# Attention on one Trainium2 chip: rows grouped in chunks of 64, the last key block of each item halved

**Profile.** How to read it: one execution, slowest core, us unless ns; L and a number is a source line. 1 busy time by engine, 2 the same in 40 slices (tenths; PEclk the granted TensorE clock), 3 DMA queues, 4 the chain that set the end, 5 groups by cost and what they waited for, 6 DMA issues and landing times.

```text
span 1898.8 us, 29411 instructions; the slowest of 8 cores (1892.2 to 1898.8 us)
## 1 busy us (share of the span) xinstructions
PE 1815.4 (96%) x10896; PEld 950.2 (50%) x10896; DVE 871.3 (46%) x1737; ACT 681.4 (36%) x988; POOL 112.4 (6%) x118
## 2 busy tenths in 40 slices
PE   2889999999999999999989999999999999999999
PEld 2666555555555555555544444444444444444444
DVE  4655377777777777777784221222122122122210
ACT  1343477777777777777773000000000000000000
POOL 2333000000000000000000000000000000000000
PEclk9899999999999999999989999999999999999999
DMA  9875322122122122122216765565566556655620
GB/s 261 247 229 136 65 46 36 33 46 45 23 46 45 24 46 46 23 46 46 38 31 119 153 129 102 110 136 114 103 124 133 102 107 134 116 103 121 135 67 22
DMA packets 30522, 174.94 MB, mean 92 GB/s; under 512 B 3504, under 2 KB 7600, under 8 KB 15792
## 3 DMA queue, kind: packets, MB, share of 16 engines
q0 software_dynamic: 14112, 102.80, 32.9%
q1 hardware_dynamic: 16272, 70.26, 10.8%
HBM read 259.06 MB, written 16.78 MB: 145 GB/s over the span
## 4 chain that ended last, share of the span: by engine, by line
PE 90%; issue 3%; DVE 3%; DMA 2%; ACT 1%; POOL 1%; DVEq 0%; SPq 0%; ACTq 0%; POOLq 0%
PE psE L722 23%; PE psE L688 23%; PE psQ L570 20%; PE psV L683 7%; PE psT L665 6%; PE psS L651 6%; PE psKV L609 3%; DMA xblk<-x 2%; PE psV L570 2%; PE psT L586 1%; DVE lnst L367 1%; DVE qat L410 1%; ACT pt L546 1%; POOL xn_tm L325 1%; DVE sb L427 1%
## 5 line engine op out<-in xcount | busy, mean ns | idle before, releaser
L570 PE MATMUL psQ<-xnt,wqs 128*128 128x512 bf16 x1888 | 447.8, 379 | 12.1 <-DVE qat L410 12.1
L688 PE MATMUL psE<-xnt,wit 128*128 128x512 bf16 x2048 | 450.5, 380 | 1.0 <-DVE wit L453 1.0
L722 PE MATMUL psE<-qat,wot 128*128 128x512 bf16 x2048 | 447.1, 379 | 0.0
L546 ACT COPY pt<-psT 128x1024 bf16<-128x1024 bf16 (+5 forms) x384 | 292.7, 797 | 141.9 <-PE psT L665 141.8
L535 ACT ACTIVATE pb<-sb,mx 128x2048 bf16<-128x2048 f32 (+7 forms) x256 | 322.2, 1259 | 49.4 <-DVE mx L427 48.2
L722 PEld LDWEIGHTS psE<-qat,wot 128*128 128x128 bf16 x2048 | 200.1, 98 | 241.9
L427 DVE CUSTOM_DVE_ANT_0 sb<-psS,rel_s 128x1024 f32<-128x1024 f32 (+3 forms) x256 | 261.4, 1021 | 130.1 <-PE psS L651 112.6
L688 PEld LDWEIGHTS psE<-xnt,wit 128*128 128x128 bf16 x2048 | 200.3, 98 | 239.7 <-issue 2.0
L480 DVE SCALAR_TENSOR_TENSOR wit<-wit,sct 128x4096 bf16<-128x4096 bf16 x31 | 137.2, 4424 | 338.8 <-DMA wit<-wqi 338.8
L570 PEld LDWEIGHTS psQ<-xnt,wqs 128*128 128x128 bf16 x1888 | 173.8, 98 | 180.7 <-issue 15.4
L489 DVE TENSOR_TENSOR xo<-psE,xo 128x512 f32<-128x512 f32 x64 | 41.2, 685 | 355.4 <-PE psE L688 355.4
(11 more groups left out here) (44 smaller groups left out, 589.4 us busy)
## 6 DMA issues: line engine op xcount, KB each, us to landing
xblk<-x SPq DMA_DIRECT2D x16, 2048.0 KB, 13.5
wqs<-wq POOLq DMA_DIRECT2D x32, 1024.0 KB, 9.9
wit<-wqi POOLq DMA_DIRECT2D x32, 1024.0 KB, 11.7
wot<-wo POOLq DMA_DIRECT2D x32, 1024.0 KB, 19.1
xo<-xT SPq DMA_DIRECT2D x32, 512.0 KB, 18.8
out<-xo SPq DMA_DIRECT2D x32, 512.0 KB, 14.8
wkvb<-wkv POOLq DMA_DIRECT2D x1, 2048.0 KB, 25.4
sct<-scales SPq DMA_DIRECT2D x32, 64.0 KB, 16.8
```

Of the source, the lines that this page charges most:

```text
L546: e.copy(bass.AP(pt, c0, [[18 * 512, 128], [512, b - a], [1, 128]]), psT[:, i % 2 * 1024:i % 2 * 1024 + (b - a) * 128].rearrange("p (i c) ...
L570: ins = e.matmul(q_bank(i)[:], wqs[:, w0:w0 + 128], xnt[:, dt * 1024 + qc * 512:dt * 1024 + (qc + 1) * 512], start=(dt == 0), stop=(dt == 31))
L688: return e.matmul(e_bank(ob, half), wit[ob % 3][:, dt * 128:(dt + 1) * 128], xnt[:, dt * 1024 + half * 512:dt * 1024 + (half + 1) * 512], ...
L722: ins = e.matmul(e_bank(ob, half), wot[ob % 4][:, h * 128:(h + 1) * 128], qat[:, h * 1024 + half * 512:h * 1024 + (half + 1) * 512], start ...
```

**Starting point.**

| what | value |
|---|---|
| median of 3 runs | 1901.57 us (1900.94 to 1902.2) |
| time of the profiled execution | 1900.36 us |
| its span, slowest core | 1898.8 us |
| spans of the eight cores | 1892.2 to 1898.8 us |
| granted TensorE clock, mean by core | 0.991 to 0.995 |
| TensorE (PE) busy | 1815.4 us, 96% |
| weight loads (PEld) busy | 950.2 us, 50% |
| VectorE (DVE) busy | 871.3 us, 46% |
| ScalarE (ACT) busy | 681.4 us, 36% |

**Reference program.**

```python
xn = layernorm(x)                                  # x: 4 x 2048 x 4096, float32
q  = (xn @ Wq).reshape(B, S, 32, 128)
k, v = split(xn @ Wkv)                             # one key/value head of 128 for all 32 query heads
scores = einsum('bqhd,bkd->bhqk', q, k) * 128**-0.5 + slope[h] * (pos_k - pos_q)
probs  = softmax(where(pos_k <= pos_q, scores, -inf))
attn   = einsum('bhqk,bkd->bqhd', probs, v).reshape(B, S, 4096) @ Wo
W      = (w_q - 128) * scales                      # w_q: 4096 x 4096 integers, one scale per 32 columns
out    = x + attn + xn @ W.T
```

**Modification.** Rows are assigned to cores in chunks of 64. Of each 256 rows, half 0 owns the chunks 0 and 3 and half 1 the chunks 1 and 2, so that the second 64 queries of an item can use its last key block and the first 64 cannot. The transpose of that last block takes only the partitions 64 to 127 of the probabilities and writes 64 columns, and the V products of the odd key blocks leave out the 64 query columns that don't use them. Scores, bias, exponential and normalisation keep their sizes. For the query blocks 0 to 3 a second, rolled identity swaps the two halves of the transposed columns; the eviction of their V result swaps them back. Keys and values are stored by chunk, for which the V eviction of a row block is split in two and the K eviction is strided.

```diff
+OWN = ((0, 3), (1, 2))
+OTHER = ((2, 1), (3, 0))
...
+def load_rows(half):
+
+    return np.concatenate([rows_of(key_region(t), (OWN if t < 8 else OTHER)[half]) for t in range(NT)])
...
 kv_evict(t):
-                e.tensor_copy(vt[:, s * 128:(s + 1) * 128], psKV[:, k0 + 128:k0 + 256]).then_inc(ke_ok, 1)
+                lo0, hi0 = (r, r + 128) if t < 8 else (r + 128, r)
+                e.tensor_copy(vt[0:64, lo0:lo0 + 128], psKV[0:64, k0 + 128:k0 + 256])
+                e.tensor_copy(vt[64:128, hi0:hi0 + 128], psKV[64:128, k0 + 128:k0 + 256]).then_inc(ke_ok, 1)
...
 kt_evict(t):
-                e.tensor_copy(kt[:, s * 128:(s + 1) * 128], psKT[:, t % 2 * 128:(t % 2 + 1) * 128]).then_inc(kte_ok, 1)
+                e.tensor_copy(bass.AP(kt, k0, [[2048, 128], [step, 2], [1, 64]]),
+                              psKT[:, t % 2 * 128:(t % 2 + 1) * 128].rearrange("p (i c) -> p i c", c=64)
+                              ).then_inc(kte_ok, 1)
...
 av_evict(i):
-                e.tensor_copy(qat[:, q0:q0 + 512], psV[:]).then_inc(ao_ok, 1)
+                if lo:
+                    e.tensor_copy(bass.AP(qat, q0 + 64, [[NH * 1024, 128], [128, 4], [-64, 2], [1, 64]]),
+                                  psV[:].rearrange("p (i s c) -> p i s c", s=2, c=64)).then_inc(ao_ok, 1)
+                else:
+                    e.tensor_copy(qat[:, q0:q0 + 512], psV[:]).then_inc(ao_ok, 1)
...
 p_transposes(g):
-                        ins = e.transpose(psT[:, gid % 2 * 1024 + i * 128:gid % 2 * 1024 + (i + 1) * 128],
-                                          p_slice(g, n)[:, kb * 128:(kb + 1) * 128], ident[:])
+                        t0 = gid % 2 * 1024 + i * 128
+                        p = p_slice(g, n)[:, kb * 128:(kb + 1) * 128]
+                        if kb < 2 * j + 1:
+                            ins = e.transpose(psT[:, t0:t0 + 128], p, ident if j >= 4 else swapped)
+                        elif j >= 4:
+                            ins = e.transpose(psT[:, t0 + 64:t0 + 128], p[64:128], ident[64:128, 64:128])
+                        else:
+                            ins = e.transpose(psT[:, t0:t0 + 64], p[64:128], ident[64:128, 64:128])
...
 by_v(i):
-                        w = (4 - kb // 2) * 128
+                        w = (4 - kb // 2) * 128 - kb % 2 * 64
                         rhs, o0 = pt[:, (17 - kb) * 512:(17 - kb) * 512 + w], 0
                     else:
-                        o0 = max(0, kb // 2 - 4) * 128
+                        o0 = max(0, kb // 2 - 4) * 128 + (kb % 2 * 64 if kb >= 8 else 0)
                         rhs, w = pt[:, kb * 512 + o0:(kb + 1) * 512], 512 - o0
```

More of the change, by code:

```diff
@@ L48, in j_at, with key_region, rows_of @@
     return 3 - p if p < 4 else p
[L51 to L57, removed]
+def key_region(t):
+    return j_at(t) if t < 8 else t - 8
+OWN = ((0, 3), (1, 2))
+OTHER = ((2, 1), (3, 0))
+def rows_of(region, chunks):
+    return np.concatenate([region * 256 + c * 64 + np.arange(64) for c in chunks])
+def load_rows(half):
+    return np.concatenate([rows_of(key_region(t), (OWN if t < 8 else OTHER)[half]) for t in range(NT)])
 ORDER = [7, 0, 6, 1, 5, 2, 4, 3]
@@ L131, in build_rel @@
     out = np.zeros((128, 2048), dtype=np.float64)
[L132 to L136, removed]
+    own, oth = rows_of(0, OWN[half]), rows_of(0, OTHER[half])
+    key = np.concatenate([own[:64], oth[64:], oth[:64], own[64:]])
+    for r in range(8):
+        k = (r - 7) * 256 + key[None, :] - own[:, None]
+        out[:, r * 256:(r + 1) * 256] = np.where(k <= 0, k, -1e30)
     return out.astype(np.float32)
@@ L162, in build_nc @@
     scales_d = nc.dram_tensor("scales", [128, D], F32, kind="ExternalInput").ap()
-    ident_d = nc.dram_tensor("ident", [128, 128], F32, kind="ExternalInput").ap()
+    ident_d = nc.dram_tensor("ident", [128, 256], F32, kind="ExternalInput").ap()
     rel_d = nc.dram_tensor("rel", [128, 2048], F32, kind="ExternalInput").ap()
@@ L190, in build_nc @@
           at("xo2", [128, 1024], F32, offset=O_KT)]
-    ident = at("ident_s", [128, 128], BF16, offset=O_SM)
+    ident2 = at("ident_s", [128, 256], BF16, offset=O_SM + 2432)
+    ident = ident2[:, 0:128]
+    swapped = ident2[:, 128:256]
     sct = at("sct", [128, 3 * 128], F32, offset=O_SM + 256)
@@ L313, in gpsimd_program @@
         def gpsimd_program(e):
-            e.dma_start(out=ident[:], in_=ident_d).then_inc(ident_ld, 16)
+            e.dma_start(out=ident2[:], in_=ident_d).then_inc(ident_ld, 16)
             def wq_load(h):
@@ L387, in kv_evict @@
                 k0 = t % 2 * 512
-                s = key_slot(t)
+                r = key_region(t) * 256
                 e.tensor_copy(knat[:, t % 2 * 128:(t % 2 + 1) * 128], psKV[:, k0:k0 + 128])
-                e.tensor_copy(vt[:, s * 128:(s + 1) * 128], psKV[:, k0 + 128:k0 + 256]).then_inc(ke_ok, 1)
+                lo0, hi0 = (r, r + 128) if t < 8 else (r + 128, r)
+                e.tensor_copy(vt[0:64, lo0:lo0 + 128], psKV[0:64, k0 + 128:k0 + 256])
+                e.tensor_copy(vt[64:128, hi0:hi0 + 128], psKV[64:128, k0 + 128:k0 + 256]).then_inc(ke_ok, 1)
             def kt_evict(t):
-                s = key_slot(t)
+                r = key_region(t) * 256
+                k0, step = (r, 192) if t < 8 else (r + 128, -64)
                 e.wait_ge(kt_ok, t + 1)
-                e.tensor_copy(kt[:, s * 128:(s + 1) * 128], psKT[:, t % 2 * 128:(t % 2 + 1) * 128]).then_inc(kte_ok, 1)
+                e.tensor_copy(bass.AP(kt, k0, [[2048, 128], [step, 2], [1, 64]]),
+                              psKT[:, t % 2 * 128:(t % 2 + 1) * 128].rearrange("p (i c) -> p i c", c=64)
+                              ).then_inc(kte_ok, 1)
             ln_stats(0)
@@ L586, in x_transposes @@
                     ins = e.transpose(psT[:, gid % 2 * 1024 + i * 128:gid % 2 * 1024 + (i + 1) * 128],
-                                      xn_tm[:, x0:x0 + 128], ident[:])
+                                      xn_tm[:, x0:x0 + 128], ident)
                 ins.then_inc(tr_ok, 1)
@@ L594, in k_transpose @@
                 e.transpose(psKT[:, t % 2 * 128:(t % 2 + 1) * 128], knat[:, t % 2 * 128:(t % 2 + 1) * 128],
-                            ident[:]).then_inc(kt_ok, 1)
+                            ident).then_inc(kt_ok, 1)
             def kv_product(t, d0, d1):
@@ L769 @@
         b, half = c // 2, c % 2
-        perm = np.concatenate([np.arange(t * 128, (t + 1) * 128) for t in load_blocks(half)])
+        perm = load_rows(half)
         in_maps.append({
@@ L774 @@
             "wq": wq, "wkv": wkv, "wo": wo, "wqi": wqi, "scales": scales,
-            "ident": np.eye(128, dtype=np.float32),
+            "ident": np.concatenate([np.eye(128), np.roll(np.eye(128), 64, axis=1)], axis=1).astype(np.float32),
             "rel": build_rel(half),
@@ L784 @@
         oc = np.asarray(res.results[c]["out"], dtype=np.float32)
-        for i, t in enumerate(load_blocks(half)[:8]):
-            out[b, t * 128:(t + 1) * 128, :] = oc[:, i * 128:(i + 1) * 128].T
+        out[b, load_rows(half)[:1024], :] = oc.T
     return out
```

**Estimate beforehand.** The prediction took TensorE to bound the attention stage, with slack on VectorE and ScalarE. From 1901.6 us, less 13.8 for columns, plus 84 for tile changes, less 9 absorbed by waits, it forecast 1963 us, range 1888 to 1992 us.

**After the run.** New time over old: 1.0144, so slower.

The changed kernel takes 1929.95 us (median of 4 runs, 1929.77 to 1930.2) against 1901.88 us before: 28.1 us more, ratio 1.0144 with a 95% interval of 1.0111 to 1.0176. It is slower. One of the 4 runs of before, at 2011.54 us, was in a slower state of the chip that comes up in some executions of any kernel; the ratio leaves it out, and without it the median is 1901.57 us.

A forecast was written before the change was run, and what follows sets the result against it.

The forecast's parts named there:

- the price of one change: Attention stage: TensorE's tile changes twice per item, 512 times, each exposing 164 ns if the array empties, 84 us added.
- The gain of the columns: Attention stage: fewer columns save 6.9 us in V products and at most 6.9 us in transposes, about 13.8 us together.
- strongest way to the other side: TensorE in attention: tiles of both sizes flow without a gap, 13.8 us return nearly whole, 1889 us; faster had 0.33.
- What the waits absorb: Attention stage: TensorE's present waits on evictions, 11.1 us at transposes and 12.1 us at Q product, absorb perhaps 9 us.
- The first stage: Before attention: a third small VectorE copy per row block and a strided eviction add under 3 us off the path.

**Why the prediction was wrong.**

It forecast 1963 us in a range of 1888 to 1992 us. The direction and the mechanism, that TensorE stops each time the rows go from 128 to 64 and back, were right; the rise of 61 us was twice the measured 28.1 us.

**The main cause.** The short transposes use 64 rows of the array between matmuls that use all 128, and each change of that size stops the stream of TensorE: in the starts of the matmuls 96 ns beyond the usual distance open in front of the short transpose and 105 ns behind it, 256 times, 53.3 us exposed in all. With the short transpose over 66 rows, nearly the same size but too many rows for a tile (the part of the array that an instruction is issued on) of 64, the gaps vanish and the kernel takes 1894.2 us instead of 1930.0. With it issued twice in a row the time rises by only 4.9 us, so it is the change that costs, not the matmul. That changing the tiling mode drains TensorE is stated by the Trainium skill, TensorEngine Tiling (Array Packing), Key Properties. This case's traces agree in that TensorE stops for about 100 ns at each change; they don't show the tiling mode itself, nor that the stop is a drain.

**The step that failed: the price of one change.** The prediction put 164 ns on each, the 220 ns of a transpose less the 56 ns after which the next one follows, as if the array had to carry the last matmul to the end of its record. The starts show 96 and 105 ns, 51 to 53 us where 84 were put. So the length of a matmul's record, whose end is modelled, is no measure of what is exposed when the stream stops. The Trainium skill, TensorE: Matmul & The Clock Gate, Single matmul latency, has a constant of 166 ns, beside its columns, for a single matmul at the high clock. As the price of each of the 512 changes it would give 85 us, an estimate from that page near the prediction's own, and the trace does not bear it out. What part of the 96 to 105 ns is the emptying of the array and what part the weight load that can't go ahead stays open: at the changes the load leads its matmul by 4 ns in the median, elsewhere by at least 26 ns, and no run separates the two.

**The gain of the columns** was put at 6.9 us for the V products and at most 6.9 us for the transposes. Streaming fell by 7.0 and 7.4 us. That 13.8 us would come back nearly whole if nothing stopped, as the prediction's strongest way to the other side had it (1889 us), was too much: with 66 rows, without the gaps, the kernel gains 7.7 us. With the last blocks transposed whole and only the V products shorter it gains 4.6 us, and the short transposes add 3.1 us. Two things take the rest. When TensorE gets through sooner, it waits more at the same producers: with 66 rows the exposed time of the attention stretch is 47.9 us, where it was 43.0 us before. And the first stage is longer by 1 to 2 us.

**What the waits absorb** while TensorE is slowed was put at 9 us and was 12.7 us. It is the same coupling seen from the other side: idle time on evictions shrank from 12.1 to 7.4 us at the Q product and from 11.4 to 5.3 us at the transposes while TensorE was slowed.

**The first stage** was put off the path, with under 3 us of added VectorE work. The split of the V eviction adds 4.6 us of it, since a copy of 64 partitions takes as long as one of 128, and a part reaches the path. Between the two profiles the first scores begin 2.8 us later on the mean of the cores. By the spans of 19 other runs of the kernel before, whose profiled execution was an early one, it is 1.3 to 1.9 us. The split of the V eviction alone, put into the kernel before, raised the time by 2.9 us, of which by the same reckoning 1.4 us lie in the first stage. Which wait carries a VectorE copy through to the end of that stage was not followed.

The sum with the measured terms: -14.4 (columns) + 53.3 (changes of size) - 12.7 (waits absorbed) + 1.3 to 1.9 (first stage) = 27.5 to 28.1 us, beside 28.1 us between the medians. Nearly all of the excess of the forecast is the one term of the changes, put 31 us too high; the other errors are 4 us or less.

**What to carry to other kernels.**

Before shortening a matmul by its rows, look at what stands next to it: in a stream of 128-row matmuls one of 64 rows cost some 200 ns here, against some 28 ns of columns that it saved. Save columns and use more than 64 rows, as the transpose over 66 rows did without a gap, or put the matmuls of one size together, since a second one in a row cost 39 ns. And when the busy time of TensorE rises while its work falls, compare the starts of neighbouring matmuls with their usual distance by columns, because overlapping records hide such gaps.

**What the runs showed of the hardware.**

- The exposed time of a change in front of a 64-row matmul was 96 to 97 ns, whatever stood before it (a V product of 64 columns, transposes of 128, scores of 256 or 512), and 105 ns behind it, at a mean granted clock of 0.99; it did not depend on whether the rows were 0 to 63 or 64 to 127.
- The weight load led its matmul by 4 ns in the median at these changes, and by at least 26 ns everywhere else.
- A V product of 64 columns over 128 rows was followed after 28 ns, a transpose of 66 columns over 66 rows after 34 ns, and the first of two 64-row transposes in a row after 39 ns: at this size the columns alone don't set the distance.
- A VectorE copy from PSUM of 64 partitions by 128 columns took 273 to 295 ns, one of 128 partitions 280 ns.
- The `64*128` of a row of TensorE is the rows and columns that are used, not the tile: 66 rows are shown as `66*128`.
